# A planned instruction order for the last batch and the tail of a Perceiver layer

**Profile.** One profiled execution on the slowest core, in us unless ns is written; L12 is line 12 of the kernel. 1 busy time (PEld: TensorE's weight loads), 2 busy tenths in 40 slices (PEclk: granted clock), 3 DMA queues, 4 the chain that ended last, 5 costly groups with the idle time before them and its releaser, 6 DMA issues.

```text
span 430.5 us, 10716 instructions
## 1 busy us (share of the span) xinstructions
PE 374.2 (87%) x4360; PEld 268.7 (62%) x4360; DVE 340.2 (79%) x737; ACT 228.0 (53%) x469; POOL 204.9 (48%) x193
## 2 busy tenths in 40 slices
PE   1896879999999999999999999999997977874977
PEld 1343336776867677677667767776776754563855
DVE  3545967997998799799889988997897857958453
ACT  2442247557656755765676577557656841130440
POOL 2590215873693488169547816960474624202000
PEclk9996999999999999999999999999998879988597
DMA  8476955125604640660445056203600000000001
GB/s 307 165 195 154 332 198 137 39 77 161 144 7 155 139 93 12 201 153 23 154 110 121 2 179 150 59 3 87 145 3 2 2 2 0 2 0 1 2 2 50
DMA packets 15161, 40.51 MB, mean 94 GB/s; under 512 B 3780, under 2 KB 5444, under 8 KB 15108
## 3 DMA queue, kind: packets, MB, share of 16 engines
q1 hardware_dynamic: 14456, 38.78, 32.0%
q0 software_dynamic: 384, 0.79, 0.8%
q10 hardware_dynamic: 272, 0.26, 0.2%
HBM read 18.04 MB, written 0.52 MB: 43 GB/s over the span
## 4 chain that ended last, share of the span: by engine, by line
DVE 47%; PE 41%; ACT 5%; issue 4%; DMA 1%; POOL 1%; DVEq 0%; POOLq 0%
DVE unit_max L834 26%; PE pj L1096 16%; DVE probs_lo L361 5%; DVE v_stack L828 5%; PE bank L1035 3%; PE acc_banks L1057 3%; PE max_banks L1110 3%; DVE k_lo L823 2%; PE pj L891 2%; PE max_banks L891 2%; PE bank L891 2%; DVE neg_max_hilo L841 2%; ACT probs L585 2%; PE acc_banks L891 1%; PE bank L1067 1%
## 5 line engine op out<-in xcount | busy, mean ns | idle before, releaser
L361 POOL TENSOR_TENSOR probs_lo<-probs 128x512 f16<-128x512 f32 x120 | 133.0, 1113 | 115.9 <-ACT probs L585 113.6
L585 ACT ACTIVATE probs<-bank 128x512 f32<-128x512 f32 (+1 forms) x208 | 123.3, 596 | 63.9 <-PE bank L1035 62.9
L834 DVE TENSOR_REDUCE unit_max<-max_banks 128x1 f32<-128x401 f32 x256 | 133.7, 566 | 9.0 <-PE max_banks L1110 8.7
L1110 PE MATMUL max_banks<-k_stack,q_stack 96*128 96x401 f16 x256 | 87.4, 345 | 11.2 <-DVE unit_max L834 7.1
L361 DVE TENSOR_TENSOR probs_lo<-probs 128x512 f16<-128x512 f32 (+1 forms) x88 | 72.7, 835 | 15.5 <-ACT probs L585 15.4
L1035 PE MATMUL bank<-q_stack,k_stack 98*128 98x128 f16 (+1 forms) x832 | 82.2, 222 | 1.4 <-ACT q_stack L627 1.1
L1057 PE MATMUL acc_banks<-v_stack,probs 128*128 128x65 f16 (+1 forms) x832 | 73.4, 193 | 3.4 <-DVE probs_lo L361 1.9
L1060 PE MATMUL acc_banks<-v_stack,probs_lo 128*128 128x33 f16 (+1 forms) x832 | 70.3, 179 | 0.0
L1035 PEld LDWEIGHTS bank<-q_stack,k_stack 98*128 98x128 f16 (+1 forms) x832 | 60.2, 100 | 14.3 <-ACT q_stack L627 1.3
L1057 PEld LDWEIGHTS acc_banks<-v_stack,probs 128*128 128x128 bf16 (+1 forms) x832 | 61.8, 98 | 8.8 <-DVE probs_lo L361 2.9
L1096 PE MATMUL pj<-w_kv_hi,ctx 128*128 128x256 f16 (+1 forms) x208 | 58.1, 279 | 5.6 <-DVE k_lo L823 5.0
(11 more groups left out here) (208 smaller groups left out, 431.2 us busy)
## 6 DMA issues: line engine op xcount, KB each, us to landing
ctx<-ctxT SPq DMA_DIRECT2D x8, 1601.0 KB, 6.8
k_stack<-k_hi SPq DMA_DIRECT2D x128, 100.1 KB, 2.2
k_stack<-k_lo SPq DMA_DIRECT2D x64, 100.1 KB, 2.2
w_attn_sb<-w_attn SPq DMA_DIRECT2D x1, 1024.0 KB, 7.7
w_ffn_sb<-w_ffn SPq DMA_DIRECT2D x1, 1024.0 KB, 10.1
vectors<-vecs SPq DMA_DIRECT2D x1, 896.0 KB, 5.5
q_stack_all<-k_stack SPq DMA_DIRECT2D x12, 64.0 KB, 3.0
q_stack_all<-k_stack POOLq DMA_DIRECT2D x12, 64.0 KB, 2.8
```

What stands on the lines that cost most here:

```text
L361: eng.tensor_tensor(out=Plo[0:kn, g, :], in0=P32[0:kn, g, :], in1=P32[0:kn, g, :].bitcast(bf16)[:, 1::2], op=ALU.subtract).then_inc(done, 1)
L585: act.activation(P32[0:kn, g, :], bank[i % 2][0:kn, :], ACT.Exp, bias=EXP_SHIFT, scale=EXP_SCALE).then_inc(exp_done, 1)
L834: dve.tensor_reduce(m2[:, u // 4, u % 4:u % 4 + 1], ab2[:, u % 2, 0:UW], AX.X, ALU.max)\
L1110: pe.matmul(ab2[:, u % 2, 0:UW], Qcur[nb][0:96, g, :, :].rearrange("p h q -> p (h q)"), Ks[nb][0:96, g, a:a + UW], start=True, stop=True). ...
```

**Timings so far.**

| what | value |
|---|---|
| median of 3 runs | 432.54 us (431.37 to 433.55) |
| profiled execution: its own time | 432.43 us |
| profiled execution: span in the trace | 430.5 us |
| busy TensorE, VectorE, ScalarE, GpSimd | 374.2, 340.2, 228.0, 204.9 us |
| last attention output (end of L859's last run) | 351.4 us from the start of the span |

**Reference program.**

```python
x = x + xattn(layernorm(x), ctx_1024)    # x (8, 64, 256), context (8, 1601, 256)
x = x + attn(layernorm(x))
x = x + ffn(layernorm(x))

def xattn(x, mem):                       # 16 heads of 16, softmax over 1601 keys
    k, v = split(mem @ W_kv); q = x @ W_q
    return softmax(q k^T / 4) v @ W_proj + b_proj
def attn(x):                             # one head of 256 over the 64 rows of a batch
    q, k, v = x @ Wq.T + bq, x @ Wk.T + bk, x @ Wv.T + bv
    a = sigmoid(layernorm(q) layernorm(k)^T / 16 - log(64))
    return ((a v) @ Wo.T + bo) * layerscale
def ffn(x):                              # 32 of the 64 rows of each batch, by a gate
    gate = sigmoid(x @ Wg); idx = top_k(gate, 32); s = x[idx]
    o = softmax((s Wq)(s Wk)^T / 4)(s Wv) @ Wo          # 16 heads of 16
    out[idx] = o * gate[idx]                            # other rows stay zero
    return out
```

**Modification.** The common order of the last batch and the tail is replaced by one written list for each engine (`LAST_PLAN`). In TensorE's list a word is a stage, its tile, its PSUM bank and, in six places, a number of products to run first: fp16 products of 256 columns into that bank, which the stage then overwrites. The transposes and projections of tiles 0 to 2 (`OT`, `X1`) and the first transposes of the next stage stand between the steps of the last batch. The normalisations of x1 and of q and k (`XN`, `QN`) are one ScalarE activation each with scale and bias instead of a VectorE instruction, and GpSimd makes the bias with two more small operations. The sigmoid's reciprocal is one VectorE instruction per tile instead of two, and ScalarE copies the two blocks to their places. In the last batch VectorE makes 16 of the 26 rests instead of 18. Some stages are split in two words (`GZ`/`SE`, `KA`/`KB`, `ZA`/`ZB`).

```diff
-LAST_LO = [i for i in range(26) if i % 3 != 1 or i > 22]
+LAST_LO = [0, 2, 4, 6, 7, 9, 11, 13, 14, 16, 18, 20, 21, 23, 24, 25]
...
-TILE_STAGES = ["OT", "X1", "XN", "XT", "QK", "V", "QN", "QT", "S2", "SG", "OO", "X2", "YN", "GA", "RK", "GZ"]
-PAIR_STAGES = ["K3", "Q3", "V3", "S3", "SX", "ST", "PV", "ZT"]
-BESIDE_LAST = []
-
-
-def tail_order():
-
-    early = [s[1:] for s in BESIDE_LAST]
-    left = {t: [(s, t) for s in TILE_STAGES if (s, t) not in early] for t in range(4)}
-    pair = [[(s, p) for s in PAIR_STAGES] + [("OU", 2 * p), ("OU", 2 * p + 1)] for p in range(2)]
-    order = []
-    while left[3]:
-        for t in range(3):
-            if left[t]:
-                order.append(left[t].pop(0))
-        if not left[1] and pair[0] and order[-1] != ("GZ", 1):
-            order.append(pair[0].pop(0))
-        order.append(left[3].pop(0))
-    while pair[1]:
-        order += pair[0][:1] + pair[1][:1]
-        del pair[0][:1], pair[1][:1]
-    return early, order
+LAST_PLAN = {
+    "PE": (
+        "s:0 s:1 OT:0:6 s:2 OT:1:4 s:3 s:4 p:0 s:5 p:1 s:6 p:2 s:7 p:3 s:8 p:4 s:9 p:5 s:10 p:6 s:11 p:7 "
+        "p:8 s:12 s:13 p:9 p:10 s:14 p:11 s:15 OT:2:6 s:16 s:17 p:12 p:13 p:14 X1:0:6 s:18 s:19 p:15 p:16 "
+        "s:20 p:17 s:21 X1:1:6 s:22 p:18 p:19 p:20 p:21 s:23 s:24 X1:2:4 s:25 XT:0:6 p:22 p:23 p:24 V:0:6 "
+        "p:25 XT:1:5 QK:0:7 OT:3:0 QK:1:6 X1:3:0 XT:2:7 V:1:1 QT:0:2 QK:2:7 S2:0:1 QT:1:2 XT:3:1 V:2:0 "
+        "S2:1:1 QK:3:7 OO:0:1 V:3:0 OO:1:1 X2:0:2 X2:1:1 QT:2:0 QT:3:2 S2:2:0 S2:3:2 OO:2:2:8 GT:0:0 "
+        "X2:2:2:3 OO:3:1 GZ:0:0 SE:0:7 X2:3:1 GT:1:1:12 GT:2:2 GZ:1:1:12 SE:1:7 KA:0:1 GT:3:7 Q3:0:0 "
+        "GZ:2:2 KB:0:6 V3:0:3 GZ:3:1 SE:2:2 SE:3:7 KA:1:6 S3:0:3 Q3:1:2 KB:1:1 V3:1:0 S3:1:1:5 PV:0:0 "
+        "ZA:0:0:6 PV:1:1 ZB:0:0 OU:0:2 ZA:1:1 ZB:1:0 OU:1:2 OU:2:0 OU:3:2 "),
+    "ACT": (
+        "s:0 s:1 s:2 s:3 s:4 s:5 s:6 s:7 s:8 s:9 s:10 s:11 OT:0 s:12 s:13 s:14 s:15 OT:1 OT:2 s:16 s:17 "
+        "s:18 s:19 s:20 s:21 s:22 XN:0 s:23 s:24 s:25 XT:0 XN:1 e XT:1 XN:2 OT:3 QN:0 XT:2 QT:0 QN:1 XN:3 "
+        "S2:0 QT:1 XT:3 S2:1 SG:0 QN:2 SG:1 OO:0 OO:1 QN:3 QT:2 QT:3 S2:2 YN:0 S2:3 SG:2 OO:2 SG:3 OO:3 "
+        "GZ:0 SE:0 YN:1 YN:2 YN:3 GZ:1 SE:1 KA:0 GZ:2 Q3:0 GZ:3 V3:0 SE:2 KA:1 SE:3 Q3:1 SX:0 V3:1 SX:1 "
+        "ZA:0 ZA:1 "),
+    "DVE": (
+        "r:0 r:2 r:4 r:6 r:7 r:9 r:11 r:13 r:14 r:16 X1:0 r:18 r:20 r:21 X1:1 r:23 r:24 r:25 X1:2 e V:0 "
+        "QK:0 QK:1 X1:3 V:1 QK:2 SG:0 V:2 SG:1 QK:3 V:3 X2:0 X2:1 YN:0 SG:2 GA:0 SG:3 RK:0 X2:2 YN:1 YN:2 "
+        "X2:3 GA:1 GA:2 YN:3 RK:1 GA:3 RK:2 RK:3 KB:0 S3:0 KB:1 ST:0 S3:1 PV:0 ST:1 PV:1 ZB:0 OU:0 ZB:1 "
+        "OU:1 OU:2 OU:3 "),
+    "POOL": (
+        "r:1 r:3 r:5 r:8 r:10 r:12 r:15 r:17 r:19 X1:0 XB:0 r:22 X1:1 ON:0 XB:1 X1:2 XB:2 QK:0 QK:1 X1:3 "
+        "XB:3 QK:2 QK:3 X2:0 X2:1 X2:2 X2:3 "),
+}
+
+
+def plan_of(engine):
+
+    return [(w[0],) + tuple(int(n) for n in w[1:]) for w in (word.split(":") for word in LAST_PLAN[engine].split())]
...
-        norm_stages = [s for s in early + late if s[0] in ("X1", "QK", "X2")]
+        tail_banks = {f"{w[0]}{w[1]}": w[2] for w in plan_of("PE") if len(w) > 2}
+        uses = list(tail_banks)
+        powers = {e: [f"{w[0]}{w[1]}" for w in plan_of(e) if w[0] in ("X1", "QK", "X2")] for e in ("DVE", "POOL")}
 
...
-        def walk(step, behind):
+        def walk(engine, step, tail):
...
             run(before_last, 6, 7, 0)
-            run(last_phase(behind), 7, None, 1)
-            for stage in late:
-                step(("TAIL",) + stage, None, None, None, None)
+            for s in plan_of(engine):
+                if s[0] in ("s", "r", "p"):
+                    step((s[0].upper(), s[1]), 7, None, 1, 0)
+                elif s[0] == "e":
+                    step(("E",), 7, None, 1, 0)
+                else:
+                    tail(s[0], s[1], s[3] if len(s) > 3 else 0)
 
...
             def tail(stage, t):
-                if (stage, t) in norm_stages:
-                    k = norm_stages.index((stage, t))
-                    at = {"X1": slice(4 + t, 5 + t), "QK": slice(8 + 2 * t, 10 + 2 * t), "X2": slice(16 + t, 17 + t)}[stage]
-                    pool.wait_ge(ve_ready, k + 1)
-                    pool.tensor_tensor(out=rstd[:, at], in0=rstd[:, at], in1=minus_half[:, at], op=ALU.pow)\
+                at = {"X1": slice(4 + t, 5 + t), "QK": slice(8 + 2 * t, 10 + 2 * t), "X2": slice(16 + t, 17 + t)}
+                if stage in at:
+                    w, k = at[stage], powers["POOL"].index(f"{stage}{t}")
+                    pool.wait_ge(ve_ready, powers["DVE"].index(f"{stage}{t}") + 1)
+                    if stage != "X2":
+                        pool.tensor_scalar(minus_mean[:, w], mv[:, w, 0], -1.0, None, ALU.mult).then_inc(nm_step, 1)
+                    pool.tensor_tensor(out=rstd[:, w], in0=rstd[:, w], in1=minus_half[:, w], op=ALU.pow)\
                         .then_inc(rstd_ready, 1)
-                if stage == "X1":
-                    pool.wait_ge(*done(f"x1{t}"))
+                    if stage != "X2":
+                        pool.wait_ge(rstd_ready, k + 1)
+                        pool.wait_ge(nm_step, sum(p[:2] != "X2" for p in powers["POOL"][:k + 1]))
+                        pool.tensor_tensor(out=minus_mean[:, w], in0=minus_mean[:, w], in1=rstd[:, w], op=ALU.mult)\
+                            .then_inc(nm_ready, 1)
+                elif stage == "XB":
+                    pool.wait_ge(*done(f"X1{t}"))
                     pool.tensor_tensor(out=x1b[:, t, :], in0=x1[:, t, :], in1=vec[:, 4, :], op=ALU.add)\
                         .then_inc(x1b_ready, 1)
+                elif stage == "ON":
+                    pool.wait_ge(st_ready, HALVES * B)
+                    for p in range(2):
+                        pool.memset(v3[p][:, :, 16:17], 1.0).then_inc(v3_ones, 1)
...
+            for s in plan_of("POOL"):
+                if s[0] == "r":
+                    probs_rest(pool, 7, s[1], 1, lo_pool)
+                else:
+                    tail(*s[:2])
 
...
+                elif stage == "XN":
+                    act.wait_ge(nm_ready, sum(q[:2] != "X2" for q in powers["POOL"][:powers["POOL"].index(f"X1{n}") + 1]))
+                    act.activation(xln[:, n, :], x1[:, n, :], ACT.Identity, scale=rstd[:, 4 + n:5 + n],
+                                   bias=minus_mean[:, 4 + n:5 + n]).then_inc(xln_ready, 1)
...
+                elif stage == "QN":
+                    act.wait_ge(nm_ready, sum(q[:2] != "X2" for q in powers["POOL"][:powers["POOL"].index(f"QK{n}") + 1]))
+                    for m in range(2):
+                        part, k = qk[:, n, D * m:D * m + D], 8 + 2 * n + m
+                        last = act.activation(part, part, ACT.Identity, scale=rstd[:, k:k + 1],
+                                              bias=minus_mean[:, k:k + 1])
+                    last.then_inc(qkn_ready, 1)
...
+                elif stage == "SG":
+                    if n == 0:
+                        act.wait_ge(aT_zero, 1)
+                    act.wait_ge(sg_ready, n + 1)
+                    for b2 in range(2):
+                        rows = slice(64 * b2, 64 * b2 + 64)
+                        last = act.activation(aT[rows, n, rows], sg[rows, n, :], ACT.Copy)
+                    last.then_inc(aT_ready, 1)
...
-            def normed(stage, t, k, src, dst):
-
-                dve.wait_ge(rstd_ready, norm_stages.index((stage, t)) + 1)
-                return dve.tensor_scalar(dst, src, mv[:, k, 0:1], rstd[:, k:k + 1], ALU.subtract, ALU.mult)
...
-                elif stage == "XN":
-                    normed("X1", t, 4 + t, x1[:, t, :], xln[:, t, :]).then_inc(xln_ready, 1)
...
-                elif stage == "QN":
-                    for m in range(2):
-                        part = qk[:, t, D * m:D * m + D]
-                        last = normed("QK", t, 8 + 2 * t + m, part, part)
-                    last.then_inc(qkn_ready, 1)
...
                 elif stage == "SG":
-                    if t == 0:
-                        dve.wait_ge(aT_zero, 1)
-                    dve.wait_ge(*done(f"s2{t}"))
+                    dve.wait_ge(*done(f"S2{t}"))
                     link(dve.tensor_scalar(sg[:, t, :], sg[:, t, :], 1.0, None, ALU.add))
-                    for b2 in range(2):
-                        rows = slice(64 * b2, 64 * b2 + 64)
-                        last = dve.reciprocal(aT[rows, t, rows], sg[rows, t, :])
-                    last.then_inc(aT_ready, 1)
+                    dve.reciprocal(sg[:, t, :], sg[:, t, :]).then_inc(sg_ready, 1)
...
-            def begin(name):
-
-                sem_, count = done(name)
+            def begin(name, warm):
+
+                free, count = done(name)
                 if count > 1:
-                    pe.wait_ge(sem_, count - 1)
-                return use_bank(name)
+                    pe.wait_ge(free, count - 1)
+                elif tail_banks[name] < 4:
```

(175 more changed lines are left out.)

170 lines of the change are left out of this document (62 added, 108 removed).

**Forecast.** From 350 us to the end the engines take turns and no one engine bounds the whole. Terms 5 + 6.6 - 2 + 5 + 6 = 20.6 us off, 432.5 to about 412 us, range 402 to 423.

**Effect.** Faster: a run takes 4.2% less time than it did.

| | before | after |
|---|---|---|
| median | 432.51 us | 415.06 us (413.24 to 416.06) |
| ratio to before, 95% interval | 1 | 0.9582 (0.9549 to 0.9616) |
| span of the profiled execution | 430.5 us | 411.3 us |
| mean granted TensorE clock in it | 0.948 | 0.983 |
| VectorE busy, ScalarE busy, GpSimd busy | 340.2, 228.0, 204.9 us | 334.1, 235.5, 212.2 us |

What follows compares the result with a forecast made beforehand.

Steps and rivals of the forecast that it cites:

- The move into the last batch: Tail's head: 10 us go, about 5 us of projections and transposes move into the last batch; net 5 us off.
- The path by which the time would have come out slower: Last batch: late projection operands hold score products in TensorE's queue; batch grows some 29 us, time about 436 us; slower 0.08.
- The overlap: At 390 to 400 us, VectorE's ranking overlaps with other tiles' products: about 6 us off.
- Work off VectorE: Tail: VectorE loses half the k_stack normalisations, all in ctx, about half the reciprocals: 6.6 us off, most on the path.
- GpSimd's two added operations: Two small operations, about 0.7 us each, lengthen each tile's chain; with tiles staggered about 2 us of that shows.
- The clock: Stretches at 0.59 and 0.75: TensorE at full clock would save 4 and 2 us; filling products secure some 5.

**Why the prediction was right in time and direction, and where its terms were off.**

The forecast was 412 us (402 to 423). The kernel took 415.06 us against 432.51, a gain of 17.45 us.

The main cause is the placement of the work in a separate order for each engine. With all of the tail's arithmetic on its old engines and no filling products, the new order alone took 419.4 us against 433.66, 14.26 us or 82% of the gain. Before the change the four tiles went through each stage in turn, so that VectorE and TensorE waited for each other: from the last attention output to the last tile's selection the trace shows 50.9 us with VectorE busy for 37.18. With the new order alone it was 36.8 us with VectorE busy for 32.79, at the same granted clock (0.84 before, 0.85 then): VectorE's idle time fell from 13.7 to 4.0 us, and the other 4.4 us are work of VectorE that moved into the last batch.

- The move into the last batch, put at 5 us net: right. With those stages put back behind the batch the kernel took 421.02 us against 433.47, which leaves 12.45 us; the move is worth 5.0 us (about 6.5 by the traces). The batch itself grew by 3.4 us (25.0 to 28.4), less than the 5 us that I added. The path by which the time would have come out slower, score products held up by late operands of inserted stages, would have made the batch 29 us longer and did not open.
- The overlap, put at 6 us: right in kind, wrong in place. I counted one stretch, the ranking of the rows on VectorE, as covered by other tiles' products. With the order alone TensorE still waited 2.0 and 1.5 us there, against 5.8 and 0.6 before; that is some 3 us. Most of what went away lies ahead of it: VectorE's waits of 2.9 us for the products of the attention's output, 2.2 us for those of queries and keys and 1.8 us for ScalarE's exponentials, of which 0.2 us was left. The placement's 14.26 us less the 5.0 us of the move leave about 9 us. They hold what the clock gave with the new order: behind the last batch the order alone had about 21 us at half clock against 30 before, an estimated 2 us at the 0.27 us for each that filling products brought in the old order.
- Work off VectorE, put at 6.6 us: this step failed. I took VectorE's busy time as time on the path. In the new order VectorE has gaps: with the normalisations of x1, q and k back on it, it was busy for 3.3 us more in the tail's first stretch, and that stretch grew by 1.2 us. That kernel took 416.27 us against 433.56, 17.29 us off, not told apart from the change itself; my term gave these operations 4.4 us. The operation is also dearer on the other engine, 592 to 598 ns on ScalarE against 407 to 456 ns on VectorE; how much of the missing gain that took is not shown. The Trainium skill's page "Trainium Architecture — The Big Picture", section "The five engines, in one table", lists simple arithmetic as what ScalarE is not for; the trace agrees, by those numbers.
- GpSimd's two added operations, put at 0.7 us each and 2 us of loss: over-sized. They took 0.23 and 0.20 us for q and k; what they cost in time was not tried by itself.
- The clock, put at 5 us for the filling products: the mechanism is there, its sum was counted twice. In the old order filling products do bring that (428.11 us against 433.56, 5.45 us). In the new order they bring 0.5 us (without them 416.62 us against 433.56, 16.94 off), which is within the noise. Behind the last batch the profiled execution of before had about 30 us at half clock, that of the new kernel without filling products 10 and with them 7, so little was left for them to give back. And where they lifted the clock from 0.50 to 1.00 at 385 to 390 us, the profiled execution had 0.50 at 400 to 405 us instead, behind the many small products of the gated attention; the last stretch of the tail kept its length (14.1 to 13.6 us). The records show the two levels 0.50 and 1.00 here, 1.2 and 2.4 GHz, and values between them only in windows that hold a change. The Trainium skill's page "TensorE: Matmul & The Clock Gate", section "Part 1: The HAM clock gate", says that the default state is throttled and activity releases it. The trace of the kernel before agrees: behind 5.8 us in which TensorE waited for the ranking, the clock was 0.50 from 395 to 405 us, and behind TensorE's full 5 us from 400 to 405 and from 405 to 410 it was 1.00 from 410 to 415 us.

So the errors partly cancelled, which is luck. For the filling products and the relieved VectorE, GpSimd's loss deducted, I had 9.6 us (6.6 - 2 + 5); all of this together is the 3.2 us that placement leaves (17.45 - 14.26), and the runs don't divide it further. The overlap, with the clock that rose with it, was about 3 us larger than forecast (2 if the move is taken from the traces). The forecast time was 3 us too low. The placement's own parts behind the last batch (stage order, PSUM banks, split stages) were not tried one by one, nor was the smaller share of rests that VectorE makes in the last batch.

**What to carry to other kernels.**

In a tail where every engine waits for the next, look for the stretch in which one engine is nearly full and the other nearly idle, in turns: a staggered order for each engine moves both at once, and here brought 14.3 of 17.5 us without touching the arithmetic. Don't add the gains of overlap, of a relieved engine and of a raised clock: once the turns overlapped, the relieved engine had gaps, and the new kernel without filling products already had only 10 us at half clock behind the last batch instead of 30. Undo the parts one by one before keeping filler work; here it could not be told from nothing.

**What the runs showed of the hardware that was not expected.**

Time at half clock was worth less than half of itself. With filling products in the old order the profiled execution had about 10 us at 0.50 behind the last batch instead of about 30, and the kernel became 5.45 us faster: about 0.27 us for each us at half clock, not 0.5, with what the filling products themselves cost deducted. TensorE does not bound all of that time: from 390 to 400 us VectorE was busy for 9.11 us and TensorE for 3.97. How long TensorE is at half clock also differs between executions of one kernel: the new order without filling products and with the normalisations back on VectorE took 413.49 us at a mean granted clock of 0.979 and 419.32 us at 0.959. And the clock can fall behind a stretch in which TensorE was mostly busy: in the kernel after it was 0.50 at 400 to 405 us, behind 395 to 400 with 4.02 of 5 us busy in 250 products, most of them small.
